# Second-layer routing split into three calls, and keys and queries of the attention steps moved

## The diff under test

- The routing of the second layer is done in three calls, for batches 0 to 15, 16 to 23 and 24 to 31. The pieces of the first two (first, second, pick, take, place, rows_of, fix) are put at the ends of steps 21 to 34, the third follows the last step; `second` and `rows_of` are split in two for that, into `pick` and `fix`.
- Selections: GpSimd makes those of groups 0 and 1 (batches 0 to 7) at the ends of its steps 30 to 36, VectorE those of groups 2 to 4 in steps 34 and 35, and 5 to 7 about the last call. Each group has a buffer of its own.
- ScalarE spreads the keys, in four pieces a batch (scale by a column of `band`), where VectorE did it with one multiplication.
- The query product is written to the fourth quarter of bank 4, behind the three transposes, and not to the half of bank 6 beside the turned output. The transpose of the second layer norm's rows (`HB`) moves behind the value products.
- The first three masks are loaded ahead and expanded by GpSimd before the attention's steps, during the first layer's experts.

```diff
-        sel = per("sel", [128, G, ROWS1])
+        sel_late = per("sel", [128, G, ROWS1])
+        spare = raw[:, :, :].rearrange("p a d -> p (a d)")
+        other = wqk[:, :, :].rearrange("p a d -> p (a d)")[:, 0:ROWS1]
+        sel = ([rowbuf[:, g * G * ROWS1:(g + 1) * G * ROWS1].rearrange("p (b r) -> p b r", b=G) for g in range(4)]
+               + [spare[:, g * G * ROWS1:(g + 1) * G * ROWS1].rearrange("p (b r) -> p b r", b=G) for g in range(2)] + sel_late)
...
+        CALLS1 = ((0, 16), (16, 24), (24, 32))
+        LAYER1 = len(CALLS)
+        POOLED = 2
...
+            sp.wait_ge(K["turned"], len(units))
+            for b in range(TURNS):
+                sp.dma_start(mk[b][:, :], mask_v[b]).then_inc(C[f"in{b}"], 16)
...
-                if inside(b):
-                    v = b % TURNS
-                    pool.wait_ge(C[f"in{v}"], 16 * (b // TURNS + 1))
-                    if b >= 4:
-                        pool.wait_ge(C["nmT"], b - 3)
-                    pool.tensor_scalar(nmh[b % 4][:, :, :, 2:32],
-                                       mk[v][:, :].rearrange("p (g t) -> p g t", g=HG).unsqueeze(1).to_broadcast([128, HG, HG, 30]),
-                                       0.0, -BIG, ALU.is_equal, ALU.mult).then_inc(C["mb"], 1)
+                if inside(b) and b >= TURNS:
+                    masks(b)
+                if n == 30:
+                    pool.wait_ge(L["rows"], 1)
+                for b in {30: (0,), 31: (1,), 32: (2,), 33: (3,), 34: (4,), 35: (5,), 36: (6, 7)}.get(n, ()):
+                    select(b)
+
+            def masks(b):
+
+                v = b % TURNS
+                pool.wait_ge(C[f"in{v}"], 16 * (b // TURNS + 1))
+                if b >= 4:
+                    pool.wait_ge(C["nmT"], b - 3)
+                pool.tensor_scalar(nmh[b % 4][:, :, :, 2:32],
+                                   mk[v][:, :].rearrange("p (g t) -> p g t", g=HG).unsqueeze(1).to_broadcast([128, HG, HG, 30]),
+                                   0.0, -BIG, ALU.is_equal, ALU.mult).then_inc(C["mb"], 1)
+
+            def select(b):
+
+                s = sel[b // G][:, b % G, :]
+                pool.tensor_scalar(s, iota_row[:, :], sl[0][:, b:b + 1], None, ALU.is_equal).then_inc(L["selp0"], 1)
+                if b:
+                    pool.wait_ge(L["selp"], b)
+                pool.tensor_scalar(other, iota_row[:, :], sl[1][:, b:b + 1], None, ALU.is_equal).then_inc(L["selp0"], 1)
+                pool.wait_ge(L["selp0"], 2 * b + 2)
+                pool.tensor_tensor(s, s, other, ALU.add).then_inc(L["selp"], 1)
 
             presets()
+            for b in range(TURNS):
+                masks(b)
             pool.wait_ge(F["out"], 16 * E)
             for n in STEPS:
                 step(n)
...
                 pool.wait_ge(L["c1"], b + 1)
                 pool.tensor_tensor(cm[:, b, :], cm[:, b, :], cn[b % 2], ALU.add).then_inc(L["c"], 1)
 
-            pool.wait_ge(L["sel0"], 1)
+            pool.wait_ge(L["rows"], len(CALLS1))
+            pool.wait_ge(L["disp"], 4)
...
-                    act.activation(qT[b % TURNS][:, :], bank[6][:, 0:S], ACT.Identity)
+                    act.activation(qT[b % TURNS][:, :], bank[4][:, QU], ACT.Identity)
                     act.activation(blocks(vx[b % 4], 0, M, DK), vs[:, b, :].rearrange("p (g j d) -> p g j d", g=HG, j=HG),
                                    ACT.Identity).then_inc(C["qve"], 1)
+                    for j in range(HG):
+                        last = act.activation(kb[b % TURNS][:, j, :], kT[:, b, :], ACT.Identity, scale=band[:, j:j + 1])
+                    last.then_inc(C["kb"], 1)
                 exponentials(n - 1, 0)
+                if n == 22:
+                    router_exp(LAYER1, *CALLS1[0])
+                elif n == 30:
+                    router_exp(LAYER1 + 1, *CALLS1[1])
 
...
                     pe.wait_ge(C["oTe"], b + 1)
-                    if inside(n):
-
-                        pe.wait_ge(C["qve"], n + 1)
+                    if b:
+
+                        pe.wait_ge(C["norm"], b)
                     for u in range(2):
                         last = pe.transpose(bank[6][:, 256 + u * D:256 + (u + 1) * D], oT[b % 2][:, u * S:(u + 1) * S], ident[:, :])
                     last.then_inc(C["oq"], 1)
+                    if n in (26, 33):
+                        ranks(LAYER1 + (26, 33).index(n), bank[6])
                 if n >= -1:
                     x = xT[n % 2]
                     pe.wait_ge(C["x1e"], n + 2)
...
                     if n >= 4:
                         last.then_inc(C["kw"], 1)
                     if inside(n + 1):
-                        if inside(n - 3):
-
-                            pe.wait_ge(C["norm"], n - 2)
-                        elif n >= 0:
-                            pe.wait_ge(C["qve"], n + 1)
-                        pe.matmul(bank[6][:, 0:S], wT[:, W_QQ, :], x[:, HA], start=True, stop=True).then_inc(C["qv"], 1)
+                        pe.matmul(bank[4][:, QU], wT[:, W_QQ, :], x[:, HA], start=True, stop=True).then_inc(C["qv"], 1)
                 round_of(n, 1)
                 m = n + 1
                 if -1 <= m <= B + 4:
                     if m > -1:
 
                         pe.wait_ge(C["x1e"], m + 1)
+                    if inside(m):
+                        pe.wait_ge(C["qve"], m + 1)
                     if inside(m + 1):
                         pe.wait_ge(C["ln"], m + 2)
                         last = pe.transpose(bank[4][:, HA], ha[(m + 1) % 2][:, :], ident[:, :])
                     if inside(m - 4):
                         pe.wait_ge(C["norm"], m - 3)
                         last = pe.transpose(bank[4][:, ON], on[m % 2][:, :], ident[:, :])
-                    if inside(m - 5):
-                        pe.wait_ge(C["ln2"], m - 4)
-                        last = pe.transpose(bank[4][:, HB], hs[:, m - 5, :], ident[:, :])
-                    last.then_inc(C["x1T"], 1)
+                    if not inside(m - 5):
+                        last.then_inc(C["x1T"], 1)
                 b = n - 2
                 if inside(b):
                     pe.wait_ge(C["p"], 2 * b + 2)
...
                                 last = pe.matmul(bank[7][32 * j:32 * j + 32, u * S:(u + 1) * S], vx[b % 4][:, at:at + 32],
                                                  pT[b % 2][:, g, j * S:(j + 1) * S], start=(r + u == 0), stop=(r + u == 2))
                     last.then_inc(C["pv"], 1)
+                if inside(m - 5):
+                    pe.wait_ge(C["ln2"], m - 4)
+                    pe.transpose(bank[4][:, HB], hs[:, m - 5, :], ident[:, :]).then_inc(C["x1T"], 1)
 
...
-            ranks(len(CALLS), bank[0])
-
-            for g in range(B // G):
-                pe.wait_ge(L["sel"], g + 1)
+            def dispatch(g):
+
+                if g < POOLED:
+                    pe.wait_ge(L["selp"], G * (g + 1))
+                else:
+                    pe.wait_ge(L["sel"], g - POOLED + 1)
                 if g >= 2:
 
                     pe.wait_ge(L["dev"], g - 1)
                 for j in range(G):
-                    last = pe.matmul(bank[2 + 2 * (g % 2) + j // 2][:, j % 2 * ROWS1:(j % 2 + 1) * ROWS1], hs[:, g * G + j, :], sel[g % 2][:, j, :],
+                    last = pe.matmul(bank[2 - 2 * (g % 2) + j // 2][:, j % 2 * ROWS1:(j % 2 + 1) * ROWS1], hs[:, g * G + j, :], sel[g][:, j, :],
                                      start=True, stop=True)
                 last.then_inc(L["disp"], 1)
+
+            for g in range(3):
+                dispatch(g)
+            ranks(LAYER1 + 2, bank[6])
+            for g in range(3, B // G):
+                dispatch(g)
             pe.wait_ge(L["dev"], B // G)
             experts_pe(1)
...
+            def select(g):
+
+                for j in range(G):
+                    b = g * G + j
+                    last = dve.tensor_scalar(sel[g][:, j, :], iota_row[:, :], sl[0][:, b:b + 1], None, ALU.is_equal)
+                last.then_inc(L["sel0"], 1)
+                dve.wait_ge(L["sel0"], g - POOLED + 1)
+                for j in range(G):
+                    b = g * G + j
+                    last = dve.scalar_tensor_tensor(out=sel[g][:, j, :], in0=iota_row[:, :], scalar=sl[1][:, b:b + 1],
+                                                    in1=sel[g][:, j, :], op0=ALU.is_equal, op1=ALU.add)
+                last.then_inc(L["sel"], 1)
+
+            late = [routing(LAYER1 + c, 1, lo, hi, bank[6]) for c, (lo, hi) in enumerate(CALLS1)]
+
             def step(n):
                 maxima(n, 0)
+                if n == 26:
+                    late[0].take()
+                elif n == 33:
+                    late[1].take()
                 b = n - 3
...
-                b = n + 1
-                if inside(b):
-                    if b >= TURNS:
-
-                        dve.wait_ge(C["t"], 2 * (b - TURNS) + 2)
-                    dve.tensor_tensor(kb[b % TURNS][:, :, :], kT[:, b, :].unsqueeze(1).to_broadcast([128, HG, M]),
```

(81 more changed lines are left out.)

## The program it belongs to

```python
def _L1_xattn_ref(Q, K, V, mask, W_Q, W_K, W_V, W_O):     # 16 heads of 8
    scores = jnp.einsum('bhqd,bhkd->bhqk', q, k) / jnp.sqrt(jnp.float32(DK))
    scores = jnp.where(mask == 0, -jnp.inf, scores)
    weights = jnp.nan_to_num(jax.nn.softmax(scores, axis=-1), nan=0.0)
    attn = jnp.einsum('bhqk,bhkd->bhqd', weights, v)
    return merged(attn) @ W_O.T
def _L1_ffn_ref(x, Wr, br, W1, b1, W2, b2):               # E = 8, K = 2
    probs = jax.nn.softmax(x @ Wr + br, axis=-1)
    topk_p, topk_e = jax.lax.top_k(probs, K)
    oh = jax.nn.one_hot(topk_e.reshape(B, T * K), E, dtype=jnp.int32)
    pos_all = jnp.cumsum(oh, axis=1) - oh                 # place of a token in its expert, within its batch
    keep = pos < cap                                      # cap = 20
    buf = zeros.at[flat_idx].add(x_rep * keep)            # rows of each expert
    h = jax.nn.relu(jnp.einsum('enc,ech->enh', buf, W1) + b1)
    y = jnp.einsum('enh,ehc->enc', h, W2) + b2
    return (y[flat_idx] * (p_flat * keep)).sum(over the two experts)
x = x + _L0_xattn_ref(_layernorm(x), ctx, ...)
x = x + _L0_ffn_ref(_layernorm(x), ...)
x = x + _L1_xattn_ref(_layernorm(x), ctx, ctx, mask, ...)
x = x + _L1_ffn_ref(_layernorm(x), ...)
```

## Baseline

| | us |
|---|---|
| median of 3 runs | 851.62 (849.08 to 852.66) |
| profiled execution, its own time | 844.83 |
| its span in the profile | 843.1 |
| TensorE busy in the span | 695.1 (82%) |
| VectorE busy | 517.1 (61%) |
| ScalarE busy | 369.9 (44%) |
| GpSimd busy | 401.3 (48%) |

### Its profile

One profiled execution on the slowest core, in us unless ns is written; L12 is line 12 of the kernel. 1 busy time (PEld: TensorE's weight loads), 2 busy tenths in 40 slices (PEclk: granted clock), 3 DMA queues, 4 the chain that ended last, 5 costly groups with the idle time before them and its releaser, 6 DMA issues.

```text
span 843.1 us, 15601 instructions
## 1 busy us (share of the span) xinstructions
PE 695.1 (82%) x5554; PEld 510.4 (61%) x5554; DVE 517.1 (61%) x1517; ACT 369.9 (44%) x976; POOL 401.3 (48%) x543
## 2 busy tenths in 40 slices
PE   2899998899898665799928889888988893589998
PEld 1566565565554444588815666666666662478887
DVE  2667679879888870122226777877787754943322
ACT  2778776666665213233202544545454450122232
POOL 5612223311377377200066677777777411699900
PEclk9999999999999759799957999999999995599999
DMA  6300500000011000144120111000000002005433
GB/s 138 87 12 24 195 5 1 0 2 1 11 40 39 15 22 3 56 143 128 57 57 25 29 28 27 20 20 11 12 11 12 2 2 75 1 15 151 114 107 113
DMA packets 59545, 38.20 MB, mean 45 GB/s; under 512 B 10274, under 2 KB 54996, under 8 KB 59476
## 3 DMA queue, kind: packets, MB, share of 16 engines
q1 hardware_dynamic: 55380, 32.03, 14.0%
q0 software_dynamic: 4096, 5.28, 2.3%
HBM read 26.25 MB, written 14.16 MB: 48 GB/s over the span
## 4 chain that ended last, share of the span: by engine, by line
PE 49%; DVE 31%; ACT 9%; issue 5%; POOL 3%; DMA 2%; SPq 1%; POOLq 0%; DVEq 0%; ACTq 0%
PE ps L1153 8%; PE ps L1162 8%; DVE mxa L1750 5%; PE ps L1308 4%; PE ps L1224 3%; ACT hT L690 3%; PE ps L1203 3%; PE ps L1207 2%; PE ps L987 2%; PE ps L972 2%; PE ps L1024 2%; PE ps L1350 2%; DVE ha L1767 2%; DVE hs L1799 1%; PE ps L1298 1%
## 5 line engine op out<-in xcount | busy, mean ns | idle before, releaser
L594 POOL DMA_INDIRECT yg<-res,slot_i x64 | 67.9, 1060 | 97.5 <-DMA res<-ye 81.2
L850 ACT ACTIVATE pT<-ps 120x1024 f32<-120x1024 f32 x64 | 65.6, 1025 | 103.1 <-PE ps L1228 103.1
L1750 DVE TENSOR_REDUCE mxa<-ps 128x8 f32<-128x960 f32 x64 | 73.8, 1153 | 54.6 <-PE ps L1207 54.6
L1162 PEld LDWEIGHTS ps<-w,hT 128*128 128x128 f32 x640 | 76.5, 192 | 5.1
L1203 PE MATMUL ps<-kb,qT 32*128 32x480 f32 x256 | 72.3, 642 | 7.0 <-POOL nmh L603 3.6
L1162 PE MATMUL ps<-w,hT 128*128 128x128 f32 x640 | 76.6, 275 | 0.0
L488 POOL DMA_INDIRECT rows<-hs,slot_i x64 | 65.9, 1030 | 22.2 <-issue 17.9
L1224 PE MATMUL ps<-qT,kb 32*120 32x128 f32 x1024 | 73.6, 282 | 0.8 <-ACT nmr L867 0.8
L1224 PEld LDWEIGHTS ps<-qT,kb 32*120 32x120 f32 x1024 | 61.0, 180 | 2.3 <-ACT nmr L867 1.9
L603 POOL TENSOR_SCALAR nmh<-mk 128x480 bf16<-128x480 int32 x32 | 58.6, 1832 | 2.3
L1728 DVE TENSOR_SCALAR hT<-ps 128x320 f32<-128x320 f32 x32 | 15.7, 492 | 62.1 <-PE ps L1153 62.1
(11 more groups left out here) (259 smaller groups left out, 1814.8 us busy)
## 6 DMA issues: line engine op xcount, KB each, us to landing
res<-ye SPq DMA_DIRECT2D x16, 320.0 KB, 2.9
w<-in_L_ffn_W_dram SPq DMA_DIRECT2D x16, 256.0 KB, 3.6
c_s<-in_ctx_dram SPq DMA_DIRECT2D x12, 240.0 KB, 3.2
rows<-ye SPq DMA_DIRECT2D x8, 320.0 KB, 4.3
rowbuf<-rows SPq DMA_DIRECT2D x8, 320.0 KB, 3.9
yb<-res SPq DMA_DIRECT2D x8, 320.0 KB
xs<-in_x_dram SPq DMA_DIRECT2D x8, 256.0 KB, 7.0
w<-L_ffn_experts_inter_dram SPq DMA_DIRECT2D x8, 256.0 KB, 3.4
```

The source lines that it names most:

```text
L594: pool.indirect_dma_start(out=yg[v][:, k, :], out_offset=None, in_=res_d[0], in_offset=bass.IndirectOffsetOnAxis(ap=slot_i[:, k, b:b + 1], ...
L850: act.activation(pT[b % 2][0:M, 2 * half:2 * half + 2, :], ps[0:M, 2:4, :], ACT.Exp).then_inc(C["p"], 1)
L1162: last = pe.matmul(bank[6 + r // 4][:, (r % 4) * D:(r % 4 + 1) * D], hT[s][:, c, r * 128:(r + 1) * 128], w2[s][:, c, :], start=(c == 0 and ...
L1750: dve.tensor_reduce(mxa[b % 2][:, 8 * half:8 * half + 8].rearrange("p (g j) -> p g j", g=2), ps[:, 0:2, 0:HG * M].rearrange("p g (j m) -> ...
```

## Forecast, written ahead of the run

It took TensorE's two waits as the step's removable time, with VectorE's ring of two maxima, row work and scores still limiting. 19 - 5 + 13 + 2, put as about 28 us off 851.6, gave 824 us, range 812 to 838.

## Measured

Run time went down by 4.0%.

| | median, us | range, us | runs |
|---|---|---|---|
| before | 850.35 | 848.29 to 852.66 | 4 |
| changed | 815.95 | 815.41 to 817.26 | 4 |

The ratio is 0.9597, with a 95% interval of 0.9566 to 0.9628: the change takes 34 us off. The profiled execution of the changed kernel took 816.28 us, its span is 814.4 us.

A forecast was written before the change was run, and what follows sets the result against it.

The forecast's parts named there:

- the gain of the steady step: Second attention's repeating step: 7.75 us falls by some 0.6 us, 19 us over 31 steps.
- the masks made ahead: Start of the second attention: masks prepared early save about 2 us.
- two waits of TensorE: Steady step: idle ahead of query product (6.1 us) and late transpose (4.3 us) in twelve steps, 0.87 us a step, both removed.
- let VectorE give back a quarter: Steady step: VectorE's own ring of maxima, row work and scores costs a quarter of the 0.87 us again.
- 19 us gained: Second attention: some 0.6 us saved a step, over 31 steps.
- 5 for the routing's pieces: Second attention's steps: routing put into VectorE's steps exceeds its 1.46 us idle a step here and there, charged 5 us.
- 0.65 us of keys: Steady step: VectorE loses the spreading of the keys, 0.65 us a step.
- ScalarE's four pieces: Steady step: four pieces of 120 columns, about 1.2 us, in a stretch where ScalarE waits for TensorE anyway.
- The forecast's way to a slower kernel: Steps: exponential delayed 1.2 us in each of 31, selections hold up the drain; near 874 us, chance of slower 0.03.
- The tail: Last step to second layer's experts: 20 of 36.6 us remain; 12 to 13 us gained after the drain's loss.
- a drain: Draining steps of the second attention: selections and the pool's share stretch them by about 4 us.

## Looking back

### Why the prediction was right, and where its steps missed

Forecast were 824 us with a range of 812 to 838; the kernel took 815.95 us against 850.35 us. Direction and range held. The largest term, the gain of the steady step (the step of the second attention that repeats), came out near its size from another cause than the forecast gave, and in part by luck.

**What made the kernel faster.** Two parts of nearly equal weight. Routing in three calls: with the routing put back into one call behind the last step, the kernel took 827.91 us, 12.0 us more. Spreading the keys on ScalarE: with the keys alone put back on VectorE, it took 828.65 us, 12.7 us more, the median of a wide range (824.18 to 832.64). By the traces, counted from the first layer's first expert product, ahead of which the change touches nothing, the two are worth 10.2 and 10.6 us. The start of the attention is 3.5 us earlier: from the first layer's first expert product to the attention's first row maximum it took 97.8 us before and 94.3 in the changed kernel. With each of the other four parts undone alone it stayed at 94.1 to 94.4, so the masks made ahead are what is left; they were not undone alone. The forecast gave them 2 us; in the trace of before the first mask (1.86 us) also stood behind two gathers on GpSimd (434.51 to 436.87 us), and TensorE waited for all of it. The new bank of the queries brings 2.8 us. The late transpose behind the value products, at 1.1 us, brings nothing that shows in the steps, and the ranges of the two kernels overlap. These are values of each part while the others stay changed; none was tried alone on the kernel before.

**The steady step: size right, cause wrong.** The forecast took two waits of TensorE, ahead of the query product and of the late transpose, 0.87 us a step together, as the gain to be had, let VectorE give back a quarter, and came to 0.6 us a step; a step fell from 7.756 to 7.231 us, 0.52. But moving the two products away from their waits is not what brought it: the keys are 0.41 of it, the queries' bank 0.10, the transpose's place nothing. With the queries back in their old bank, the wait of 0.51 us was there in full and a step grew by 0.10 us only. TensorE meets another wait right behind it, for ScalarE's copy of the transposed maxima. When TensorE comes early, the scores with queries as rows and those with keys as rows (the second product) no longer run interleaved, and this round of matmuls takes 1.62 us instead of 1.08.

The Trainium skill's page "TensorEngine Tiling (Array Packing)", section Key Properties, says of tiles that use parts of the array: "Different tiles can execute LdWeights and Matmul in parallel." The trace agrees: these matmuls contract over 32 rows each, and the round is 0.54 us shorter when those of both products are interleaved.

With the late transpose back ahead of the value products, steps took 7.234 us: its wait of 0.36 us in the kernel before had been for rows that VectorE finished late because it was spreading the keys.

Over all steps the forecast had 19 us gained less 5 for the routing's pieces, 14; measured were 13.6, and that they are so near is luck. It counted 31 steps, of which the four that fill the pipeline gained next to nothing (29.7 us before, 29.6 changed). With the routing in one call the other 27 took 14.7 us less than before, not 19, and the pieces cost 1.1, not 5.

**The keys: named, but not as the term that carries the step.** The forecast listed 0.65 us of keys as work that VectorE loses beside 1.46 us of idle time a step, which made it look like slack. The order within a step decides: VectorE must do all its row work between its two maxima, and TensorE's next scores wait for the second. In the changed kernel that maximum ends 0.14 us before the scores start. With the keys put back on VectorE, it ended late, the scores waited 0.37 us, and a step took 7.637 us, 0.41 of the 0.52 us gained. The idle time stands elsewhere in the step, ahead of the first maximum, where none of this row work stands.

**ScalarE's four pieces.** The forecast's way to a slower kernel was that the four pieces in which ScalarE spreads the keys delay the exponential that TensorE waits for; what it put down for that as 874 us adds up to 876 by its own terms. They take 1.25 us a step, as estimated, and delay nothing that is seen: ScalarE's idle time ahead of its exponentials fell from 103.1 to 68.1 us over the span and did not vanish.

**The pieces of routing in the steps** were charged with 5 us and cost 1.1 (27 steps took 195.9 us, and 194.8 with the routing in one call). They stand at the ends of steps, just where VectorE would be idle before the next first maximum: this idle time is 1.34 us in the steps without pieces and 0.03 us behind the first piece.

**The tail was sized well.** Forecast were 20 us from the last logits to the second layer's first expert product; it took 19.1 us, of 36.8 before. Forecast was a drain (from the last batch's first row maximum to the last logits) 4 us longer; it was 2.6 us longer than before and 4.5 longer than with the routing in one call, and VectorE makes selections there for 4.7 us before it adds the next batch's output to its rows (687.40 to 692.08 us). Left out was the end: the stretch from that first expert product on took 98.3 us against 96.9. The first stretch of experts in both kernels (10.75 us, busy us of PE, PEld, DVE, ACT, POOL, then granted clock), first before:

```profile
746.25:757.00 10.75, 10.75 (x63) 8.88 (x64) 3.56 (x7) 2.60 (x5) 10.75 (x16) 1.00 0.01 2
```

and changed:

```profile
716.15:726.90 10.75, 10.75 (x58) 8.82 (x59) 2.20 (x4) 2.11 (x4) 10.75 (x16) 0.86 0.01 2
```

The experts begin while part of the stretch is still granted the lower level of 1.2 GHz: the granted clock was 0.50 from 716.15 to 719.17 us and 1.00 from there to 726.90. The first 12 products took 4.97 us instead of 3.49, which is the 1.4 us lost. Executions of one kernel differ in this too: the two profiles with the keys put back on VectorE had 4.88 and 6.51 us for these products, and 98.1 and 99.8 us for the stretch.

The Trainium skill's page "TensorE: Matmul & The Clock Gate", section "What's actually happening", has "the default state is throttled, and activity releases the throttle"; the traces agree in part. In the changed kernel the clock rose while TensorE worked on the experts' products without a gap (busy in all 3.02 us from 716.15 to 719.17). But the level ahead of the experts did not follow TensorE's busy time from trace to trace: TensorE was busy in 5.58 of the last 8.25 us of the kernel before at a granted clock of 0.79, in 3.86 of the last 6.55 us of the changed one at 0.71, and in 5.71 of the last 11.12 us in the second profile of before at 1.00.

**The rest of the difference.** The terms of the forecast, put down as 28 us, add up to 29 (19 less 5, 13 and 2). The profiles lie 28.7 us apart and the timed runs 34; seven later executions of the kernel before had a median of 847.59 us, 31.6 above the changed kernel. Executions of the kernel before lay between 844.62 and 853.22 us over all its runs, and its first profile was a short one. A second profile, 2.7 us longer, had the same steps, drain and tail to within 0.4 us, and a first layer that started its experts 2.5 us later. Whether the longest executions differ there too is not shown.

### What to carry to other kernels

Idle time of an engine in a pipelined loop is slack only at its own place in the order: take the work between two events of which another engine waits for the second, and price what is removed from there, however idle the engine is elsewhere. A wait that TensorE shows is worth what the next wait behind it leaves, so look in the timeline at what the engine would meet if it came earlier. And a serial tail can be paid out in pieces at the ends of steps for little, 1.1 us here; the pieces that fall into the drain, where the chain already runs through the same engine, cost 4.5 us.

### What the runs showed of the hardware that was not expected

- Four matmuls with 32 contracted rows ran alone for 0.55 us before their partners started, and made a round of 1.62 us; interleaved with the 16 of the other product the same round took 1.08 us.
- TensorE's busy time of ten steps rose from 68.9 us before to 72.3 in the changed kernel with the same number of instructions (952 and 951 records): the round that lost its overlap counts as busy for 0.54 us more, so here busy time is not a fixed amount of work.
- GpSimd took about 2.0 us for the three operations of one selection of 128x160 (693.75 to 695.77 us in the chain), where VectorE took 2.5 and 2.2 us for the selections of four batches each (687.40 to 692.08).
